# The last head's square, exponentials and sum, and one step of a gate row, in a fused block of attention and gated feed-forward

### Which function is being tuned?

```python
mod = (_silu(L0_c) @ L0_wmod).reshape(L0_c.shape[0], 6, 1, -1)
sa, ca, ga, sb, cb, gb = (mod[:, 0], mod[:, 1], mod[:, 2], mod[:, 3], mod[:, 4], mod[:, 5])
ga = (2 * (ga >= 0) - 1) * jnp.maximum(jnp.abs(ga), 0.25)
gb = (2 * (gb >= 0) - 1) * jnp.maximum(jnp.abs(gb), 0.25)
h = _layernorm(x) * (1 + ca) + sa
# attention of h, heads of 128 channels
scores = jnp.einsum('bhqd,bhkd->bhqk', q, k) / jnp.sqrt(jnp.float32(D_HEAD))
probs = jax.nn.softmax(scores, axis=-1)
values = jnp.einsum('bhqk,bhkd->bhkd', probs, v)
x = x + ga * (values @ w_o)
h = _layernorm(x) * (1 + cb) + sb
# W = (wq - 128) * scale[:, None] for each of the three weights
x = x + gb * _qlinear(silu(_qlinear(h, gate)) * _qlinear(h, up), down)
```

### Which lines change?

Three things. The last of the eleven squares is issued in unit 15, behind the last exponentials and the copy of v, ahead of the load of the Silu table; before, it stood at the end of unit 14. The last head keeps its probabilities of blocks 0 and 1 in SBUF and those of blocks 2 and 3 in PSUM, and its sum is worked out by a new `sum_last`, in which every step reads one operand in PSUM. The third step of gate row `ROW_GA` is taken out of `row_finish` in unit 0 and done in unit 1; TensorE's query sums of unit 0 wait for the second step instead.

```diff
         def probs(u, j):
 
-            return prob[:, j, :] if u == LAST else ps[j][:, :]
+            return prob[:, j, :] if u == LAST and j < 2 else ps[j][:, :]
...
                 else:
                     v_copy(u)
+                    square(HT - 1)
                     act.preload_act_table(ACT.Silu)
...
-                if 0 <= u - FIRST_CHECK < HT:
+                if 0 <= u - FIRST_CHECK < HT - 1:
                     square(u - FIRST_CHECK)
...
+            def sum_last():
+
+                dve.wait_ge(s_prob, ST * HEADS)
+                dve.reciprocal(inv_sum[:, :], row_sum[:, :]).then_inc(s_inv, 1)
+                dve.wait_ge(s_sumlo, LAST)
+                dve.wait_ge(s_inv, ST * LAST + 1)
+                dve.tensor_scalar(ps[2][:, :], ps[2][:, :], inv_sum[:, 2:3], None, ALU.mult).then_inc(s_inv, 1)
+                dve.wait_ge(s_inv, ST * LAST + 2)
+                dve.scalar_tensor_tensor(prob_sum[:, :], prob[:, 0, :], inv_sum[:, 0:1], ps[2][:, :],
+                                         ALU.mult, ALU.add).then_inc(s_inv, 1)
+                dve.wait_ge(s_inv, ST * LAST + 3)
+                dve.scalar_tensor_tensor(ps[3][:, :], ps[3][:, :], inv_sum[:, 3:4], prob_sum[:, :],
+                                         ALU.mult, ALU.add).then_inc(s_inv, 1)
+                dve.wait_ge(s_inv, ST * LAST + 4)
+                dve.scalar_tensor_tensor(prob_sum[:, :], prob[:, 1, :], inv_sum[:, 1:2], ps[3][:, :],
+                                         ALU.mult, ALU.add).then_inc(s_psum, 1)
...
-                last = dve.scalar_tensor_tensor(gate, gate, 0.5, gate_sign, ALU.max, ALU.mult)
-                if r == ROW_GA:
-                    last.then_inc(s_rowdone, 1)
-                    dve.sem_inc(s_guard, 2)
-                else:
-                    last.then_inc(s_guard, 1)
+                if r == ROW_GB:
+                    gate_end(n).then_inc(s_guard, 1)
                     dve.wait_ge(s_guard, steps + 3)
...
+            def gate_a_end():
+
+                dve.wait_ge(s_guard, 2)
+                gate_end(GATE_A).then_inc(s_rowdone, 1)
+                dve.sem_inc(s_guard, 2)
...
-                sum_probs(u, [None, lambda: q_lo(u + 1)] if u < LAST else [])
                 if u < LAST:
+                    sum_probs(u, [None, lambda: q_lo(u + 1)])
                     k_lo(u + 1)
+                else:
+                    sum_last()
...
                 if ends is not None:
                     row_finish(ends)
+                if u == 1:
+                    gate_a_end()
...
                 if u - 1 in PART_OF:
-                    pe.wait_ge(s_rowdone, PART_OF[u - 1] + 1)
+                    if PART_OF[u - 1] == ROW_GA:
+                        pe.wait_ge(s_guard, 2)
+                    else:
+                        pe.wait_ge(s_rowdone, PART_OF[u - 1] + 1)
```

More of the change, by code:

```diff
@@ L802, in row_finish, with gate_end @@
                     dve.tensor_tensor(gate, gate, sd_row[:, :], ALU.mult).then_inc(s_rowdone, 1)
+            def gate_end(n):
+                gate = gates[:, n, :]
+                return dve.scalar_tensor_tensor(gate, gate, 0.5, gate_sign, ALU.max, ALU.mult)
+            def gate_a_end():
+                dve.wait_ge(s_guard, 2)
+                gate_end(GATE_A).then_inc(s_rowdone, 1)
+                dve.sem_inc(s_guard, 2)
             def col_part(k, between=None):
```

### What did one profiled run look like?

How to read it: one execution, slowest core, us unless ns; L and a number is a source line. 1 busy time by engine, 2 the same in 40 slices (tenths; PEclk the granted TensorE clock), 3 DMA queues, 4 the chain that set the end, 5 groups by cost and what they waited for, 6 DMA issues and landing times.

```text
span 317.1 us, 4239 instructions; the slowest of 8 cores (313.8 to 317.1 us)
## 1 busy us (share of the span) xinstructions
PE 306.4 (97%) x1457; PEld 256.8 (81%) x1457; DVE 220.7 (70%) x383; ACT 183.6 (58%) x349; POOL 134.6 (42%) x118
## 2 busy tenths in 40 slices
PE   7799999999999999999999999999989999999993
PEld 7788878888888888888888888888867999888882
DVE  2568897686798867977888967659777958333334
ACT  3356667568667675857396685855890437253210
POOL 1244765999474544555455745553510210000002
PEclk9979999999999999999999999999999999999999
DMA  7981981286461953376142541300400008600003
GB/s 192 299 303 36 255 242 40 96 232 160 141 198 33 314 185 99 116 251 198 33 165 79 188 166 36 132 0 3 162 36 0 2 0 259 241 0 2 0 3 134
DMA packets 12695, 39.90 MB, mean 126 GB/s; under 512 B 1792, under 2 KB 2048, under 8 KB 12160
## 3 DMA queue, kind: packets, MB, share of 16 engines
q1 hardware_dynamic: 12240, 39.21, 39.0%
q10 hardware_dynamic: 432, 0.40, 0.4%
HBM read 38.55 MB, written 1.05 MB: 125 GB/s over the span
## 4 chain that ended last, share of the span: by engine, by line
PE 86%; DVE 4%; DMA 3%; ACT 2%; issue 2%; POOL 1%; SPq 1%; POOLq 0%; DVEq 0%; ACTq 0%
PE bank L978 80%; DMA w_int<-wmod_cols 3%; PE bank L994 2%; DVE prob_sum L725 1%; PE bank L1108 1%; DVE neg_max L708 1%; ACT prob L495 1%; ACT bank L495 1%; PE bank L1053 1%; PE bank L1056 1%; PE bank L1117 1%; SPq L298 1%; PE bank L1085 0%; POOL res L443 0%; DVE prob_sum L722 0%
## 5 line engine op out<-in xcount | busy, mean ns | idle before, releaser
L978 PE MATMUL bank<-hT_hl,w_hl 128*128 128x512 f32 (+1 forms) x676 | 153.6, 382 | 0.5 <-DVE q_hl L742 0.4
L978 PEld LDWEIGHTS bank<-hT_hl,w_hl 128*128 128x128 f32 x676 | 123.4, 188 | 25.6 <-issue 1.3
L370 POOL TENSOR_TENSOR w_hl<-wqkv_raw,w_hl 128x512 fp32r<-128x512 f32 x48 | 62.2, 1311 | 31.1 <-ACT w_hl L464 26.6
L978 PE MATMUL bank<-wo_hl,v_hl 128*128 128x512 f32 x208 | 50.0, 390 | 0.0
L708 DVE TENSOR_REDUCE neg_max<-bank 128x1 f32<-128x512 f32 x64 | 42.4, 688 | 7.2 <-PE bank L978 7.1
L495 ACT ACTIVATE bank<-bank,neg_max 128x512 f32<-128x512 f32 x60 | 39.6, 660 | 12.9 <-DVE neg_max L708 12.9
L978 PE MATMUL bank<-k_hl,q_hl 128*128 128x512 f32 x192 | 46.2, 389 | 0.0
L978 PEld LDWEIGHTS bank<-wo_hl,v_hl 128*128 128x128 f32 x208 | 38.9, 188 | 8.1
L978 PEld LDWEIGHTS bank<-k_hl,q_hl 128*128 128x128 f32 x192 | 36.0, 188 | 7.5
L391 POOL TENSOR_TENSOR wo_hl<-wo_raw,wo_hl 128x512 fp32r<-128x512 f32 x16 | 20.6, 1298 | 29.4 <-ACT wo_hl L478 29.4
L396 POOL TENSOR_TENSOR v_hl<-v_sum,v_hl 128x512 fp32r<-128x512 f32 x15 | 19.5, 1302 | 26.7 <-ACT v_hl L525 26.6
(11 more groups left out here) (137 smaller groups left out, 396.3 us busy)
## 6 DMA issues: line engine op xcount, KB each, us to landing
w_int<-wffn SPq DMA_DIRECT2D x15, 768.0 KB, 6.2
wqkv_raw<-wqkv SPq DMA_DIRECT2D x15, 512.0 KB, 4.6
wqkv_raw<-wqkv SPq DMA_DIRECT2D x18, 256.0 KB, 2.7
wo_raw<-wo SPq DMA_DIRECT2D x16, 256.0 KB, 3.4
hF<-wmod_rows SPq DMA_DIRECT2D x3, 1024.0 KB, 7.2
wqkv_raw<-wffn SPq DMA_DIRECT2D x3, 768.0 KB, 5.4
w_int<-wmod_cols SPq DMA_DIRECT2D x4, 512.0 KB, 10.6
res<-x SPq DMA_DIRECT2D x4, 256.0 KB, 4.3
```

The source lines that it names most:

```text
L370: return pool.tensor_tensor(w_hl[:, h % 2, LO, cols], wqkv_raw[:, h % 2, a, :, :].rearrange("p k n -> p (k n)"), as_f32(w_hl[:, h % 2, HI, ...
L978: ins = pe.matmul(out_, lhsT_hl(left), rhs_hl(right), start=start and n == 0, stop=stop and n == len(passes) - 1)
```

### What were the times without the change?

| what | value |
|---|---|
| time, three runs | 321.26 us median, 319.45 to 345.61 |
| the profiled execution's own time | 318.95 us |
| its span (core 0, the slowest) | 317.1 us; the others 313.8 to 315.2 |
| TensorE matmul busy | 306.4 us (97%) |
| VectorE, ScalarE, GpSimd busy | 220.7, 183.6, 134.6 us |
| TensorE's share of the chain of waits | 86% |
| additions to the sum that read a PSUM bank (L725, x34) | 747 ns each |
| TensorE idle, 225 to 240 us | 1.26 to 1.27 us on every core |
| TensorE idle, 36 to 52 us | 0.53 to 0.56 us on every core |

### What happened to the run time?

Change in run time: -0.94%.

The changed kernel takes 314.46 us (median of 20 runs, 313.78 to 318.21); the kernel before, in 20 runs, takes 317.25 us (lowest 316.64). The ratio is 0.9906, 95% interval 0.9878 to 0.9934, which is 2.98 us of 317.25 (2.1 to 3.9). Two of the twenty figures of before, 321.26 and 319.45 us, and the disturbed one of 345.61 were the three runs of the table ahead of the prediction.

What follows compares the result with a forecast made beforehand. TensorE, busy in 97% of the span, was taken as the bound, so only its idle time could return: 1.27 + 0.5 = about 1.8 us, from 320.3 us to 318.5 us, range 316.7 to 320.9.

Steps and rivals of the forecast that it cites:

- From the middle of the two close times before, 320.3 us: Whole kernel: the starting time, 320.3 us, from which the forecast gain of about 1.8 us was taken.
- At the end of attention TensorE stands 1.27 us ... Gain 1.27 us: End of attention: TensorE idles 1.27 us until the last head's sum is split; the change returns all 1.27 us.
- Gain about 0.5 us: Unit 1: moving the gate row's third step removes TensorE's 0.44 us wait and about 0.1 us before the query sums.
- The square held back the exponentials: End of attention, ScalarE: without the last square (1.57 us and read-out), the last exponential ends some 1.4 us earlier.
- Four operations beside PSUM make about 3.1 us where 3.76 stood: Last head's sum, VectorE: four operations each reading a PSUM bank, mean 0.75 us, save 0.65 us.
- The excess over the idle time buys nothing: End of attention: 2.05 us earlier against 1.27 us idle; the rest gains nothing, as TensorE has its own products to finish.
- The late square delays ScalarE's weight conversions harmlessly: ScalarE: square and table load push weight conversions back about 1.5 us, still well ahead of their readers.
- The other-side rival: Late square and table load delay weight conversions or weight check: 2 to 3 us new waiting, about 321.5 us; no separate chance.

### Why the forecast fell short

The main cause of the measured gain: two stalls of TensorE are gone. One stood in unit 1, where the gate row's third step held up VectorE's row maxima; it had cost 1.08 us. The other stood at the end of attention, where the last square held up the exponentials and VectorE's first addition was stretched; it had cost 1.57 us. Together that is 2.65 us, on every core; the timed ratio gives 2.98 us (2.1 to 3.9).

The step that failed most is the base, the time from which the gain was taken. The forecast of 318.5 us lies 4.04 us above the measured 314.46 us: 3.05 us of that are the base, and 0.99 us the gain (1.8 forecast, 2.79 between the two medians). With the base right and the gain as forecast, the time would have been 315.45 us and the range 313.65 to 317.85, which holds the measured time; with only the gain right, the range would have been 315.71 to 319.91, which does not. The three moves were forecast on the right paths.

- **"From the middle of the two close times before, 320.3 us": too high by 3.05 us.** Twenty runs give 317.25 us. The profiled run had shown it: its slowest core stood at 317.1 us and the other seven at 313.8 to 315.2, and the slowest core is the metric. That core began unit 1 at 38.16 us, the others at 34.97 to 36.59; from there to the transposes all eight needed the same 208.35 to 208.38 us. The profiled execution took 318.95 us; less the 1.9 us by which that core lay above the next one, that gives 317.05 us, an estimate, within 0.2 us of the median. The spans of the two runs that made up the base are not on record, so why they were high is open. A later run of the same kernel at 320.28 us had one core at 318.5 us beside 313.5 to 314.4 on the others.
- **"At the end of attention TensorE stands 1.27 us ... Gain 1.27 us": too small by 0.3 us.** The profile draws the end of a product 0.39 us after its start, but starts in an unbroken row are 4.08/18 = 0.227 us apart. Idle time counted from the drawn end thus leaves out 0.16 us, and the first pair behind the wait runs wider (0.57 us to the next product against 0.45). From start to start, 5.51 us became 4.08 and 0.57 became 0.45; with 0.02 more to the transposes this stretch gave 1.57 us. The Trainium skill, "Perfetto Trace Analysis", section "Summary: the profiler window per engine type", says that the reported end of a TensorE instruction is an estimate; the drawn 0.39 us against the steady 0.227 us agree with that.
- **"Gain about 0.5 us" at the start: half of what it gave.** The same fault, twice: two waits stood there, 0.10 and 0.44 us of idle time, and together they hid 0.54 us more. From the scores of unit 1 to those of unit 2 the time went from 11.76 us to 10.68. With the gate row's third step alone put back in unit 0 it was 11.76 again, and 1.07 us were lost over the whole stretch of attention. I had taken the step's loss in two parts, a wait of q's low part and 0.1 us ahead of the query sums. With the query sums freed from the step but the step left in place, they started 0.27 us earlier, the later wait grew from 0.44 to 0.84 us, and nothing was won. The two waits are one loss, set by VectorE's chain from the maxima to q's low part.
- **The square held back the exponentials: right.** Moved, the reciprocal came 1.38 us earlier against the maxima (3.63 us after their start instead of 5.01); 1.4 had been forecast. With the square alone put back, 0.93 of the 1.57 us were lost again.
- **Four operations beside PSUM make about 3.1 us where 3.76 stood: right.** With the square back and the new sum kept, the query sums came 0.64 us earlier than before; 0.65 was forecast. What stretched the old addition, with both operands in SBUF, to 1.66 us is by all signs GpSimd's split of v, a subtraction in SBUF; no run took the split away. The two like additions behind it took 0.75 us each; the long one ended 0.55 us after that split in both kernels that had it (1.35 us from 231.32 in the kernel before, 1.36 us from 227.04 with the old sum put back), while an addition with one operand in PSUM took 0.75 us beside the same split. By the Trainium skill, "SBUF — State Buffer", section "Who interferes with whom", a VectorE instruction with two SBUF inputs contends with a GpSimd instruction that reads SBUF; these traces agree, 1.66 us against 0.75.
- **The excess over the idle time buys nothing: right.** The square's move alone, with the old sum, left 0.2 us; the two savings of VectorE, 1.38 and 0.64 us, are worth 1.57 us together and not 2.02. The excess was thus 0.45 us, where 2.05 less 1.27 had been forecast.
- **The late square delays ScalarE's weight conversions harmlessly: right.** Counted from the last head's maxima they came 1.17 us later (1.5 forecast). The last of them ahead of the transposes ended at 235.16 us and ScalarE then stood idle for 7.00 us, 9.73 before. The other-side rival, 2 to 3 us of new waiting, did not come: from the last query sums to the transposes it took 10.34 us, 10.49 before, and from the transposes to the last product 65.42 to 65.46 us on the eight cores, 65.43 to 65.45 before.

What the 2.98 us of the ratio hold beyond 2.65 us lies inside the interval; its cause is open.

### What carries over to other kernels?

Price a stall of a pipelined engine by the distance between two starts around it, against the same stretch where nothing waits; the idle time that the profile prints is a lower bound. Here each wait cost 0.24 to 0.30 us more than its idle time, so several short waits hide more than one long one, and with no idle time printed at all 0.2 us were still lost in one of the kernels. Before you forecast an absolute time, look at the spans of all cores: where one core lies 2 us above the rest, the run is high by about that much, and the time of a quiet run is the better base. Where two savings stand on one chain and the wait is shorter than their sum, the second is worth only what the first leaves.

### What did the runs show of the hardware?

TensorE lost more at a wait than the idle time that the profile shows: 1.57 us for one wait of 1.27 us; 0.93 for one of 0.63; 1.08 for one of 0.84; and 1.08 for two waits in a row, of 0.10 and 0.44 us. That is 0.24 to 0.30 us more for each wait.

The start of a core varies more than all the rest of it: over the six profiled runs unit 1 began at 34.56 to 38.35 us. In two of them one core began unit 1 late and had a low granted clock from 14 to 20 us. This is the view by stretches of core 0 of the kernel before; its columns are stretch, length, TensorE's busy time (products), granted clock, share and rate of DMA:

```profile
14.00:20.00 6.00, 4.68 (x27) 0.72 1.00 353
```

The same stretch of core 4 in the kernel with the square put back, whose span was 315.5 us beside 312.1 to 313.5 on the others:

```profile
14.00:20.00 6.00, 4.66 (x27) 0.77 1.00 345
```

These two cores began unit 1 at 38.16 and 38.35 us, the fourteen other cores of these two runs at 34.97 to 36.59. The clock was 1.00 in that stretch on all the others. A mean of 0.72 between the levels of 1.2 and 2.4 GHz means that part of the stretch ran at the lower one. Ahead of it TensorE had waited 1.32 us for GpSimd's column sum on both cores; core 1 of the kernel before waited 1.3 us there too and kept its clock, so that wait alone doesn't explain it, and the cause stays open. A low clock isn't needed for a late start either: in the run with the gate row's step in unit 0 and the query sums freed from it, one core began unit 1 at 37.63 us with the clock at 1.00 throughout; its TensorE had waited 1.51 and 0.95 us for the DMA of the modulation weights.

VectorE and GpSimd stretch each other in both directions: beside the gate row's third step, with two operands in SBUF, GpSimd's two splits of weights took 2.97 us and the step 1.19; apart they took 2.53 and 0.68. What a two-operand addition beside GpSimd's split of v took is told above: 1.66 us against 0.75.
